# State-space layer with experts: z of the first batch in other banks, and three state sums at other places in TensorE's order

### Which function is being tuned?

```python
h = layernorm(x) * (1 + ca) + sa
x_, z = split(h @ in_proj_w.T)                 # 256 columns each
x_ = silu(causal_conv4(x_))
dt, Bm, Cm = split(x_ @ x_proj_w.T)            # 8, 16, 16 columns
delta = softplus(dt @ dt_w.T + dt_b)
h_t = h_{t-1} * exp(delta_t * A) + delta_t * x_t * Bm_t   # 16 states per channel
y = sum over states (h_t * Cm_t) + D * x_
x = x + ga * ((y * silu(z)) @ out_proj_w.T)
h2 = layernorm(x) * (1 + cb) + sb
w = top-2 of softmax(h2 @ router_w + router_b)  # 8 experts
out = x + gb * (shared(h2) + sum_e w_e * expert_e(h2))    # 128 -> 256 -> gelu -> 128
```

### Which lines change?

For batch 0 the projection of z goes to the banks Y, which hold no sum yet: its first half ahead of the projection to B, C and dt, its second half behind it. Its silu follows that of x directly. ScalarE forms h of batch 1 ahead of the decays of batch 0. In the first scanning stage, state sum 0 goes ahead of that projection of batch 1. In the full stages, sum 2 goes behind the transposes of the normalised rows, with 5 filler transposes (`keep_busy`) in place of 12; sum 3 goes behind all up projections, and sum 4 behind the transposes of the routing weights.

```diff
+        def z_bank(n, half):
+            return Y[half] if n.i == 0 else A[half]
...
 def y_start(b):
                 if not (isinstance(b.i, int) and b.i == 0):
                     pe.wait_ge(gT_done, b.i)
+                else:
+                    pe.wait_ge(zs_done, 2)
...
 def conv_in(n, q):
-                    elif n.i > 0:
+                    elif n.i == 2:
                         pe.wait_ge(zs_done, 2 * n.i)
+                    elif n.i == 1:
+                        pe.wait_ge(sp_abs, Q)
...
             def z_proj(n, half):
-                pe.wait_ge(sp_abs, Q * n.i + half + 1)
+                if n.i > 0:
+                    pe.wait_ge(sp_abs, Q * n.i + half + 1)
+                else:
+                    pe.wait_ge(set_ev, EV_PROJ)
+                bank = z_bank(n, half)
...
 TensorE, slots(b, a, n, m):
                     y_add(a, UN - 2)
+                if b and not a:
+                    y_start(b)
+                    y_add(b, 0)
+                if n and n.i == 0:
+                    z_proj(n, 0)
                 if n:
                     x_proj(n)
+                if n and n.i == 0:
+                    z_proj(n, 1)
...
-                if b:
+                if b and a:
                     y_start(b)
...
-                if b:
+                if b and a:
                     y_add(b, 0)
-                if n:
+                if n and n.i > 0:
                     z_proj(n, 0)
                     z_proj(n, 1)
                 if b:
                     y_add(b, 1)
                 if a:
                     keep_busy(a, n, 14)
                     x1_transpose(a)
-                    keep_busy(a, n, 12)
+                if b:
+                    y_add(b, 2)
+                if a:
+                    keep_busy(a, n, 5 if b else 12)
                     router(a)
-                for k in range(M_UP):
-                    if a:
+                    for k in range(M_UP):
                         up(a, n, k)
-                    if b and k in (2, 8, 14):
-                        y_add(b, 2 + (k - 2) // 6)
+                if b:
+                    y_add(b, 3)
                 if a:
                     weights_transpose(a)
+                if b:
+                    y_add(b, 4)
+                if a:
                     shared_down(a)
...
 ScalarE, slots(b, a, n, m):
                     x_silu(n, 1)
+                    if n.i == 0:
+                        z_gate(n, 0)
                     bcdt_rows(n)
+                    if n.i == 0:
+                        z_gate(n, 1)
...
                 if n and n.i == 0:
                     load_exp_table(n)
                     skip_term(n)
+                    h_rows(m)
...
-                    if m and j == 6:
+                    if m and j == 6 and m.i != 1:
                         h_rows(m)
...
                     for u in range(3, AHEAD):
                         decays(n, u)
-                    if n.i == 0:
-                        z_gate(n)
```

More of the change, by code:

```diff
@@ L513, in z_proj @@
             def z_proj(n, half):
-                pe.wait_ge(sp_abs, Q * n.i + half + 1)
+                if n.i > 0:
[3 more added lines that the diff above has]
+                bank = z_bank(n, half)
                 for t in range(2):
                     rows_of = KC - 1 + (2 * half + t) * P
-                    last = nc.tensor.matmul(A[half][:, t * DI:(t + 1) * DI],
+                    last = nc.tensor.matmul(bank[:, t * DI:(t + 1) * DI],
                                             h_sb[:, rows_of:rows_of + P],
@@ L813, in skip_term, with z_gate @@
                                          scale=vec[:, ROW_D + q:ROW_D + q + 1]).then_inc(skip_done, 1)
-            def z_gate(n):
-                if not (isinstance(n.i, int) and n.i < 2):
+            def z_gate(n, half):
+                if n.i >= 2:
                     act.wait_ge(gT_done, n.i - 1)
                 zs = z_silu[:, n.p, :, :].rearrange("p t c -> p (t c)")
[L819 to L822, removed]
+                act.wait_ge(z_done, 2 * n.i + half + 1)
+                nc.scalar.activation(zs[:, half * 512:(half + 1) * 512], z_bank(n, half),
+                                     ACT.Silu).then_inc(zs_done, 1)
             def bcdt_rows(n):
```

### What does the profiler show before the change?

How to read it: one execution, slowest core, us unless ns; L and a number is a source line. 1 busy time by engine, 2 the same in 40 slices (tenths; PEclk the granted TensorE clock), 3 DMA queues, 4 the chain that set the end, 5 groups by cost and what they waited for, 6 DMA issues and landing times.

```text
span 718.9 us, 9754 instructions
## 1 busy us (share of the span) xinstructions
PE 612.3 (85%) x3662; PEld 478.7 (67%) x3662; DVE 583.7 (81%) x669; ACT 496.8 (69%) x894; POOL 322.4 (45%) x172
## 2 busy tenths in 40 slices
PE   6637378999899999999999989999999858996797
PEld 4214255779566966778577956796687747795576
DVE  4494999989998999979997999899997999694300
ACT  2666742989578975899388947898399915871464
POOL 1043456445644555536543564455543654463000
PEclk9859559999999999999999999999999969997899
DMA  6413244313532244123431343223422243300000
GB/s 210 197 41 135 104 144 136 119 59 136 183 116 83 108 147 146 64 113 118 165 118 58 144 176 121 78 81 133 172 68 109 118 146 118 133 1 16 0 1 16
DMA packets 26369, 77.80 MB, mean 108 GB/s; under 512 B 2817, under 2 KB 17234, under 8 KB 18130
## 3 DMA queue, kind: packets, MB, share of 16 engines
q1 hardware_dynamic: 25842, 76.75, 29.7%
q10 hardware_dynamic: 480, 0.43, 0.2%
HBM read 74.55 MB, written 2.62 MB: 107 GB/s over the span
## 4 chain that ended last, share of the span: by engine, by line
PE 49%; ACT 23%; DVE 18%; issue 7%; POOL 2%; DMA 1%; DVEq 0%; POOLq 0%; ACTq 0%
PE psum L638 9%; PE psum L482 9%; DVE state L1088 9%; ACT decay L781 7%; PE psum L509 7%; ACT gT_mix L877 6%; DVE psum L1079 4%; PE psum L606 4%; PE psum L607 4%; PE psum L608 4%; ACT h L911 3%; PE psum L623 2%; PE psum L648 2%; PE psum L527 2%; POOL state L407 1%
## 5 line engine op out<-in xcount | busy, mean ns | idle before, releaser
L407 POOL TENSOR_TENSOR state<-state,bc 128x1024 f32<-128x1024 f32 x128 | 302.3, 2362 | 318.8 <-DVE psum L1079 317.7
L1088 DVE TENSOR_TENSOR_SCAN state<-decay,psum 128x1024 f32<-128x1024 f32 x128 | 292.2, 2283 | 28.1 <-PE psum L482 9.4
L781 ACT ACTIVATE decay<-delta,a_neg 128x511 f32<-128x511 f32 x256 | 166.9, 734 | 11.0 <-DVE state L1088 10.3
L482 PE MATMUL psum<-ident,state 128*128 128x128 f32 x1024 | 143.1, 288 | 31.3 <-POOL state L407 31.3
L482 PEld LDWEIGHTS psum<-ident,state 128*128 128x128 f32 x1024 | 124.4, 149 | 56.5 <-POOL state L407 41.7
L1079 DVE TENSOR_TENSOR psum<-bc,du 128x1024 f32<-128x1024 f32 x128 | 157.5, 1231 | 4.8 <-DVE state L1088 0.5
L638 PE MATMUL psum<-down_w,h 128*128 128x128 f32 x1024 | 125.3, 276 | 0.0
L638 PEld LDWEIGHTS psum<-down_w,h 128*128 128x128 f32 x1024 | 119.2, 192 | 6.1 <-issue 6.1
L911 ACT ACTIVATE h<-psum,vec 128x512 f32<-128x512 f32 x144 | 97.6, 688 | 19.1 <-PE psum L608 17.9
L877 ACT ACTIVATE gT_mix<-psum,w 128x128 f32<-128x128 f32 x256 | 74.6, 397 | 20.3 <-PE psum L648 12.9
L509 PE MATMUL psum<-h_sb,conv_in_wT 128*128 128x512 f32 x128 | 60.9, 623 | 15.8 <-ACT z_silu L821 15.8
(11 more groups left out here) (141 smaller groups left out, 621.9 us busy)
## 6 DMA issues: line engine op xcount, KB each, us to landing
bc<-bc_rows SPq DMA_DIRECT2D x64, 1024.0 KB, 4.8
x_sb<-_attn_hidden_states_dram SPq DMA_DIRECT2D x9, 256.0 KB, 2.8
out_dram<-out_sb SPq DMA_DIRECT2D x8, 256.0 KB, 2.4
x<-_attn_hidden_states_dram SPq DMA_DIRECT2D x7, 256.0 KB, 3.0
h<-in_L_ffn_rw_dram SPq DMA_DIRECT2D x1, 1024.0 KB
bc_rows<-rows SPq DMA_DIRECT2D x8, 64.0 KB, 3.6
h<-in_L_wmod_dram ACTq DMA_DIRECT2D x1, 384.0 KB
h<-in_L_attn_in_proj_w_dram SPq DMA_DIRECT2D x1, 256.0 KB, 4.6
```

Source lines behind the costliest of these rows:

```text
L407: pool.tensor_tensor(state[:, u % STATE_RING, :, :], state[:, u % STATE_RING, :, :], bc[:, pair % BC_RING, 1, first:first + NU, :], ALU.mu ...
L482: last = nc.tensor.matmul(Y[q][:, t * P:(t + 1) * P], state[:, u % STATE_RING, s, t * P:(t + 1) * P], ident[:, :], start=False, stop=(u in ...
L781: last = nc.scalar.activation(decay[:, r, s, 1:L], delta[:, b.p, q, 1:L], ACT.Exp, scale=a_neg[:, q, k:k + 1])
L1088: nc.vector.tensor_tensor_scan(state[:, u % STATE_RING, :, :].rearrange("p n t -> p (n t)"), decay[:, u % DECAY_RING, :, :].rearrange("p n ...
```

### What were the times without the change?

| | us |
|---|---|
| median of 3 runs | 722.49 (722.17 to 725.35) |
| profiled execution, its time | 720.62 |
| its span | 718.9 |
| TensorE matmul busy | 612.3 (85%) |
| VectorE busy | 583.7 (81%) |
| ScalarE busy | 496.8 (69%) |
| GpSimd busy | 322.4 (45%) |
| chain that ended last | PE 49%, ACT 23%, DVE 18%, issue 7% |

### What was expected?

VectorE's scans and TensorE's adding of outputs before slots are scanned again were taken to bound the kernel by turns. 722.5 - 9.2 - 12.6 = 700.7 us, called 702 for small new waits, range 696 to 710.

### Faster or slower?

Faster: a run takes 3.2% less time than it did.

The changed kernel takes 699.06 us (median of 4 runs, 696.85 to 701.27) against 722.33 us (719.47 to 725.35): a ratio of 0.9682, 95% interval 0.9646 to 0.9718. The profiled execution took 698.92 us, its span is 697.2 us, 21.7 us less than before. The forecast was 702 us.

What follows compares the result with a forecast made beforehand.

Steps and rivals of the forecast that it cites:

- 9.2 us at the start: Before batch 0's fifth scan: nearly all of VectorE's 9.44 us wait goes, less 0.2 us charged; net 9.2 us.
- seven times 1.8 us in the full stages: In seven stages with scan and expert part: the logarithm comes about 1.8 us earlier, 12.6 us in all.
- a small reserve: On the whole kernel's time: small new waits, taking the forecast from 700.7 to 702 us.
- The work on z put ahead: At the start: added z matmuls fit mostly where TensorE waited for the silu of x; charged 0.2 us.
- Sum 2 in place of seven fillers: In full stages: sum 2 costs about nothing more in its new place, and 0.87 us leaves the up projections.
- Sum 3 behind and sum 4 among the later work: In full stages: sum 3 costs 0.87 us less than two sums; sum 4 fills TensorE's 1.04 us weights wait.
- The scan that needs sum 3: In a full stage: this scan slips by 0.9 us, inside what is left of VectorE's wait for the logarithm.
- the 3.20 us wait: In a full stage: VectorE's wait for the logarithm, claimed to shrink as that comes about 1.8 us earlier.
- The way to a slower kernel: Up projections always at lower clock: sum 3 late, each stage loses 2 us, about 727 us; chance of slower 0.02.

### Why was the prediction right, and where a step of it was wrong?

The forecast was 702 us from 9.2 us at the start and seven times 1.8 us in the full stages, less a small reserve; measured were 699.06 us, 23.3 us less than 722.33. The parts of the start were sized rightly; in the full stages one step was wrong and another forecast too small, together 1.8 us forecast against 1.22 measured at full clock, and the sum came out in part by luck.

**The main cause.** Two things, worth 10.1 and 13.1 us, and they add up. With the start of the change alone the kernel took 709.93 us, with the full stages' part alone 706.93 us, against 720.05 for the kernel before on the same chip. At the start, VectorE waited 9.44 us before the fifth scan because the state sum that frees its slot stood behind the projections of batch 1, and these waited for the silu of z of batch 0 in their bank; with z elsewhere and the sum ahead that wait is gone. In the full stages, state sums 3 and 4 stood between the up projections and each stopped ScalarE's gelus for 0.89 us; behind them they don't, and the logarithm for which VectorE waits (1.66 us in a stage at full clock) comes 1.22 us earlier: it ends 15.83 us behind the start of the first gelu instead of 17.05.

**The start, 9.2 us forecast: right.** The first gating of y, VectorE's product with silu(z), came 9.44 us earlier (109.09 against 118.53), and nothing was given back later. The work on z put ahead, forecast as 0.2 us, cost 0.3 us: from the second silu of x to the first scan it takes 18.03 us instead of 17.73. Of the three edits the banks of z do most: with h of batch 1 and sum 0 left at their old places the fifth scan waited 1.88 us, and the kernel took 699.22 us.

**Sum 2 in place of seven fillers, forecast as 0.87 us less in each stage: wrong, this step failed.** With only this in the full stages the kernel took 710.85 us, no less than with the start alone (709.93), and a stage at full clock 76.72 us against 76.79. I had counted TensorE's work and not what the up projections wait for. They use three banks in turn, so the fourth needs a bank that the first gelu must free, and that gelu comes after a table load of 1.28 us. Sum 2 filled that hole; taken out, it leaves TensorE waiting for the gelu for 0.55 us.

**Sum 3 behind and sum 4 among the later work, forecast as the other 0.9 us: right in direction; the forecast was too small, the two give 1.2 us.** An up projection (three matmuls, 0.23 us apart) and a gelu both take 0.70 us, so TensorE never regains a lead, and each sum between them becomes a gap of 0.89 us in ScalarE. With only these two moved the kernel took 699.44 us, and a stage at full clock 75.63 us against 75.56 in the whole change. Of the two gaps, 1.78 us, a stage gains 1.22 us: ScalarE now waits 0.62 us for the transposes of the weights behind sum 3. With sum 4 alone moved a stage gained 0.87 us and the kernel took 701.61 us. The scan that needs sum 3 slipped by 0.52 us (forecast 0.9) and this was covered, but with nothing to spare: VectorE came to the logarithm 0.07 us after it was ready. The forecast of 1.8 us in all saw more room than there was, because it took the 3.20 us wait from a stage with a stretch at the lower clock; at full clock it was 1.66 us.

**1.8 us per stage: the size came out in part by luck.** From the first gating to the last the changed kernel saves 12.82 us, 1.83 per stage. In stages at TensorE's full clock (2.4 GHz) it is 1.22 us (76.78 to 75.56). The first five stages saved 9.92 us: 5 x 1.22 = 6.1 from the order of the work and about 3.8 because the kernel before ran more of them with a stretch of some 4 us at the lower clock (1.2 GHz), which the forecast did not have: three cost 1.54 us each and a fourth 0.46, against one of 1.23 in the changed kernel. The last two stages gave 2.90 us; both kernels have longer stretches at the lower clock there, and how much of it is the order's is not shown. Against that, the time behind the last gating grew by 0.56 us, but with the same work it lies anywhere from 60.9 to 61.9 us in the traces of all the kernels.

**The way to a slower kernel did not come.** It needed the up projections at the lower clock throughout, with sum 3 so late that each stage lost 2 us; they ran at full clock in six of the seven full stages, and in the seventh only the first few did not.

### What carries over to other kernels?

When two engines pass work through a ring of banks at the same pace (here 0.70 us each), an extra piece of one of them inside the loop isn't hidden: here it became a gap of about its own length in the other, unless it stands where the first engine waits anyway. So look for the wait that would appear if the piece were taken out, and put the piece there; the idle time of the consumer (19.1 us on the gelus in the page before) says where to look. It does not say how much is to be had: 16.8 us of it went, and the full stages gave 1.22 us each by their order, because other waits of 0.52 and 0.62 us came up. Before pricing such a wait, look at it in a stage at full clock (1.66 us here) and not only in one with a slow stretch (3.20 us). And at the start of a pipeline look for a bank that isn't in use yet, if the tenant of the busy one holds up the next batch: here it took 7.6 us of a wait of 9.44, and the reordering the last 1.9.

### What did the runs show of the hardware?

- A state sum of eight 128-column transposes behind the ninth or the fifteenth up projection takes 0.79 us from its start to the next matmul's, and the second matmul behind it starts 0.31 us after the first instead of 0.23. On ScalarE it makes a gap of 0.88 to 0.89 us, in every kernel that had it there at full clock. Behind the third up projection, where TensorE had to wait for the first gelu anyway, it makes none.
- Stages with the same instructions differ by 0.5 to 1.5 us with TensorE's clock. In the profiled executions, the part from the first gating to about 550 us had five stretches of some 4 us at the lower clock in the kernel before (near 120, 291, 369, 448 and 516 us), four with the start alone (205, 283, 352 and 430 us) and with sum 2 alone moved, and two in the changed kernel (193 and 507 us), with the full stages alone, with sums 3 and 4 moved, with sum 4 alone, and with the banks of z alone. They fell between the gating and the first few up projections, never on the rest of the up projections. That the order with sums 3 and 4 among the up projections draws more of them is what these single traces suggest; why one stage gets such a stretch and the next, with the same waits ahead, does not, stays open.
